# Two-pass cross attention: where the key projection and one maximum stand in TensorE's queue, and the order of VectorE's queue

### What does this kernel compute?

```python
# x (16, 256, 128), ctx (16, 1601, 96), fp32; 16 heads of 64
h = ln(x, g1, be1);  x = attn(h, h, Wq1, Wk1, Wv1, Wo1, bo1) + x
h = ln(x, g2, be2);  x = attn(h, ctx, Wq2, Wk2, Wv2, Wo2, bo2) + x     # "cross"
h = ln(x, g3, be3);  y = h @ Wp + bp
x = y[..., :512] * gelu(y[..., 512:]) @ W2 + b2 + x

def attn(x, ctx, ...):
    q, k, v = x @ Wq, ctx @ Wk, ctx @ Wv        # in heads
    sim = einsum('bihd,bjhd->bhij', q, k) / 8
    return einsum('bhij,bjhd->bihd', softmax(sim), v) @ Wo + bo
```

### What was edited?

In steps 1 to 14 the second half of the next step's keys is projected ahead of the first value group and not behind it. In steps 0 to 14 chunk 3 is issued inside the first value group, between its high and its low part, and not behind the group (and the keys). In VectorE's queue the reduction of chunk 3 comes first, then `key_low`, then the subtraction of group 2, where it was the subtraction, `key_low`, the reduction. No instruction is added or removed.

```diff
-        maxima_at = {"V5": 0, "S1": 1, "S2": 2, "K1": 3, "V1": 4, "V2": 5, "S5": 6, "V3": 7}
+        maxima_at = {"V5": 0, "S1": 1, "S2": 2, "V0": 3, "V1": 4, "V2": 5, "S5": 6, "V3": 7}
...
                     project_k(f, 1, 1)
                     maxima("S2")
-                    values(f, s, 0)
                 else:
                     maxima("S2")
-                    values(f, s, 0)
                     if more:
                         project_k(f, s + 1, 1)
-                maxima("K1")
+                values_high(f, s, 0)
+                maxima("V0")
+                values_low(f, s, 0)
                 score_tiles(f, s, 3)
...
-                cross_low(f, s, 2)
+                maxima(3)
                 if more:
                     key_low(f, s + 1, 1)
-                maxima(3)
+                cross_low(f, s, 2)
```

### What did one profiled run look like?

One profiled execution on the slowest core, in us unless ns is written; L12 is line 12 of the kernel. 1 busy time (PEld: TensorE's weight loads), 2 busy tenths in 40 slices (PEclk: granted clock), 3 DMA queues, 4 the chain that ended last, 5 costly groups with the idle time before them and its releaser, 6 DMA issues.

```text
span 478.9 us, 11925 instructions; the slowest of 8 cores (477.1 to 478.9 us)
## 1 busy us (share of the span) xinstructions
PE 450.1 (94%) x4726; PEld 388.7 (81%) x4726; DVE 343.1 (72%) x501; ACT 333.4 (70%) x485; POOL 331.3 (69%) x356
## 2 busy tenths in 40 slices
PE   7899999999889999999999999999999999999997
PEld 7789998877678887878787888888787878787787
DVE  3797778876777867776777767677768777676435
ACT  3588887766666777677777767777777777776773
POOL 4458989374968667775879996875778484954561
PEclk9999999999999999999999999999999999999999
DMA  7946003300000000000000000000000000000000
GB/s 163 200 93 98 1 1 94 95 3 1 1 0 3 1 2 1 2 2 1 1 1 1 1 1 3 1 1 1 1 1 1 1 2 1 2 2 1 1 1 22
DMA packets 15793, 9.79 MB, mean 20 GB/s; under 512 B 11260, under 2 KB 14460, under 8 KB 15740
## 3 DMA queue, kind: packets, MB, share of 16 engines
q1 hardware_dynamic: 15308, 8.90, 9.1%
q10 hardware_dynamic: 432, 0.14, 0.2%
HBM read 8.77 MB, written 0.26 MB: 19 GB/s over the span
## 4 chain that ended last, share of the span: by engine, by line
PE 75%; DVE 14%; issue 5%; ACT 4%; DMA 1%; POOL 0%; DVEq 0%; POOLq 0%
PE psO L693 20%; PE psA L623 7%; PE psB L623 7%; PE psM L693 5%; PE psS L567 5%; DVE mx L1268 4%; DVE K2L L1253 4%; PE psB L721 3%; PE psS L731 3%; PE psB L534 3%; ACT K2H L1043 3%; PE psA L534 3%; PE psA L598 2%; DVE osb L1326 2%; DVE osb L1324 2%
## 5 line engine op out<-in xcount | busy, mean ns | idle before, releaser
L1781 POOL TENSOR_TENSOR XL<-XF,XH 124x1024 fp32r<-124x1024 f32 x64 | 153.2, 2397 | 41.9 <-ACT XH L1099 41.5
L1268 DVE TENSOR_REDUCE mx<-psS 128x2 f32<-128x804 f32 x125 | 124.2, 994 | 65.2 <-PE psS L567 65.2
L693 PE MATMUL psO<-XH,cvH 64*97 64x512 f32 x208 | 68.1, 401 | 10.3 <-DVE osb L1326 10.3
L1098 ACT ACTIVATE XF<-psA 124x1024 f32<-124x1024 f32 (+1 forms) x56 | 54.0, 965 | 30.8 <-PE psA L623 30.7
L1314 DVE TENSOR_TENSOR XL<-XF,XH 124x1024 fp32r<-124x1024 f32 (+1 forms) x48 | 64.4, 1370 | 13.8 <-ACT XH L1099 13.8
L1098 ACT ACTIVATE XF<-psB 124x1024 f32<-124x1024 f32 (+1 forms) x56 | 54.0, 965 | 28.7 <-PE psB L623 28.7
L693 PE MATMUL psM<-XH,cvH 60*97 60x512 f32 (+1 forms) x208 | 68.6, 403 | 0.0
L693 PE MATMUL psM<-XL,cvH 60*97 60x512 f32 (+1 forms) x208 | 66.1, 391 | 0.0
L693 PE MATMUL psO<-XL,cvH 64*97 64x512 f32 x208 | 66.1, 391 | 0.0
L693 PE MATMUL psM<-XH,cvL 60*96 60x512 f32 (+1 forms) x208 | 66.1, 391 | 0.0
L693 PE MATMUL psO<-XH,cvL 64*96 64x512 f32 x208 | 65.9, 390 | 0.0
(11 more groups left out here) (253 smaller groups left out, 1252.5 us busy)
## 6 DMA issues: line engine op xcount, KB each, us to landing
c_in<-in_ctxN SPq DMA_DIRECT2D x2, 558.0 KB
wvo<-in_wo SPq DMA_DIRECT2D x1, 512.0 KB, 11.8
raw_a<-in_wo SPq DMA_DIRECT2D x2, 256.0 KB, 8.1
raw_b<-in_wqT SPq DMA_DIRECT2D x2, 256.0 KB, 5.4
raw_b<-in_wkT SPq DMA_DIRECT2D x4, 128.0 KB, 4.3
raw_b<-in_wkT SPq DMA_DIRECT2D x8, 64.0 KB, 3.4
wqk<-in_wp SPq DMA_DIRECT2D x1, 512.0 KB, 6.2
cA_in<-in_ctxT SPq DMA_DIRECT2D x2, 200.5 KB
```

The lines of the kernel that those rows point to most:

```text
L693: done = mm(bank[0:w, :].rearrange("p (h q) -> p h q", h=2), v[r, k, 0:w], tile_of(probs, r, i), start=first and g == 0 and i == 0, stop=l ...
L1098: nc.scalar.activation(group_of(XF[b], g), src, ACT.Exp).then_inc(f.exp_done, 1)
L1268: nc.vector.tensor_reduce(mx[:, :, :].rearrange("p (h t) c -> p h t c", h=2)[:, :, c % NT, c // NT], halves(max_bank(s, c))[:, :, 0:SW], A ...
L1781: nc.gpsimd.tensor_tensor(lo, full, f32(hi), ALU.subtract).then_inc(f.pp_rdy, 1)
```

### How long did it take before?

| | before |
|---|---|
| time, median of 3 | 481.16 us (480.69 to 481.68) |
| profiled execution | 480.99 us; span 478.9 us |
| spans of the 8 cores | 477.1 to 478.9 us, granted clock 1.0 on all |
| TensorE matmul busy | 450.1 us (94%) |
| VectorE busy | 343.1 us (72%) |
| ScalarE busy | 333.4 us (70%) |
| GpSimd busy | 331.3 us (69%) |
| chain that ended last | PE 75%, DVE 14%, issue 5%, ACT 4% |

### What did the forecast say?

TensorE was taken to bound the cross steps; 0.68 + 0.34 us idle per step, up to 1.15 between starts, over fourteen steps gave 14.3 to 16.1 us, step 0 perhaps 0.4 more; 15.7 taken: 465.5 us, range 462.5 to 470.5 us.

### What happened to the run time?

Change in run time: -3.0%.

The changed kernel takes 466.66 us (466.16 to 467.19, median of 4 runs) against 481.42 us for the kernel before in the same comparison: a ratio of 0.9696, 95% interval 0.9679 to 0.9713. That is 14.76 us less; the forecast was 15.7 us less. Two medians further down hold one run with one die at a lowered granted clock (515.24 us with the keys' move taken out, 509.88 us of the kernel before beside VectorE's order alone) and would be 473.01 and 481.17 us without it; ratios and intervals leave such runs out.

A forecast was written before the change was run, and what follows sets the result against it.

The forecast's parts named there:

- The keys fill the first wait: Ahead of the first value group: keys run during TensorE's wait for VectorE's sum, cutting it from 0.78 to about 0.1 us.
- The second wait goes whole: At chunk 4: the reduction of chunk 3 goes ahead of the subtractions, so all 0.34 us of idle per step disappears.
- The feared way: VectorE's queue: delayed group 2 subtraction holds up chunk 4's reduction, then chunk 5; over 1.1 us lost per step, near 483 us.
- one step's gain times fourteen: Cross steps: 1.02 us of idle per step, up to 1.15 between matmul starts, times fourteen gives 14.3 to 16.1 us.
- The two shares: Per-step gain on TensorE: 0.68 us from the wait for the sums, 0.34 us from the wait at chunk 4.

### Why the prediction came out nearly right

**Main cause.** TensorE bounds the cross steps and idled twice in each: about 10.3 us in all for VectorE's sum of psO and psM ahead of the first value group, and 6.4 us ahead of score chunks for VectorE's reductions, of which 4.6 us stood at chunk 4 of steps 1 to 14, for the reduction of chunk 3, and 1.3 us once in step 0. The change took 9.6 us of the first and 5.5 us of the second away, and the span fell by 14.6 us. The two are independent and add up: with the key projection moved alone the kernel took 474.59 us (6.5 us less than its 481.04), with VectorE's new order alone 473.25 us (8.0 us less than its 481.25), and both together save 14.76 us. By the length of a common step: 21.96 us before, 21.41 and 21.38 with either one, about 20.87 with both.

**The keys fill the first wait: right in kind.** The prediction had the keys begin 3.25 us behind the start of the second score group, when the exponential of group 1 frees their buffer (in the step read, at 296.35), and cover the time at which the sums are ready. In the changed kernel they begin 3.26 us behind it (285.98 to 289.24) and end after the sums. With everything but this move in place the 10.3 us wait came back, 473.35 us. What the prediction left of the wait, about 0.1 us, was too little: between the two matmuls of chunk 2 and the keys TensorE stands about 0.3 us for the buffer, in no row of waits.

**The second wait goes whole: right, and by VectorE's order, not by where TensorE sends the chunk.** The prediction gave the reason as the reduction standing behind two subtractions. With TensorE's new order and VectorE's old one the kernel took 474.30 us, with 6.6 us of that wait; with VectorE's order alone the wait fell to 1.6 us. Sending chunk 3 behind the value group and not inside it gave 467.23 us, no difference beyond the intervals. So of the three parts of the change two carry the gain.

**The feared way did not come in a common step, and came in step 10.** The prediction's strongest objection was that the subtraction of group 2, now last of the three, would hold up the reduction of chunk 4 and through it chunk 5, with 0.1 us to spare. In a common step there were 0.4 us: that reduction ended at 295.77, chunk 5 started at 296.18. A part of the margin is that the subtraction itself got shorter, 1.47 us here instead of 1.77. In step 10 VectorE has four short instructions for the feed-forward part (L1549 and L1554) between the subtraction and the reduction of chunk 4, and the margin was gone; the changed kernel:

```profile
335.14 1.46 DVE L1314 TENSOR_TENSOR XL<-XF,XH 124x1024 fp32r<-124x1024 f32 x1
336.52 0.47 DVE L1549 BATCH_NORM_STATS2 ff_stats<-xacc 128x6 f32<-128x128 f32 x2
...
337.31 0.96 DVE L1268 TENSOR_REDUCE mx<-psS 128x2 f32<-128x804 f32 x1
```

```profile
338.32 0.45 PE L567 MATMUL psS<-K2H,qH 64*128 64x402 f32 x2
```

The reduction ended at 338.27, chunk 5 followed at 338.32, 7.86 us behind chunk 2, where the other steps of the changed kernel have 7.39 to 7.48. The step gained 0.71 us. With VectorE's order alone the same step gained nothing (22.04 us, before 22.00).

**The step that was off: one step's gain times fourteen.** The prediction took 1.02 to 1.15 us for a step and multiplied it by all of steps 1 to 14. The length per step was about right: 21.96 to 20.87 is 1.09 us, and the mean of the twelve steps other than 6 and 10 is 1.12 us (the step that was read was one of 22.13 us, a little longer than the common one). But step 6 gained 0.03 us (22.17 to 22.14). In that step GpSimd has four more instructions (the split of the next batch element's keys), its subtraction of group 3 comes last, and TensorE, no longer late itself, waits 1.13 us for it. With these four instructions moved to the idle end of step 5 the step took 21.04 us and the kernel 464.91 us. The forecast of 15.7 us is 0.9 us above the result, and these two steps hold that and more: twelve steps at 1.12 us, 0.71 us in step 10, 0.03 us in step 6 and 0.55 us ahead of the second step's sums give 14.8 us.

**The two shares were mis-sized, in opposite directions.** The prediction gave the first wait 0.68 us of a step's gain and the second 0.34 us. Alone, the keys' move shortened a common step by 0.55 us and VectorE's order by 0.58 us. The first was too high, as it was read from a step in which the first value group stood 1.18 us behind chunk 2, where the other steps of the kernel before have 1.02 to 1.07. The second was too low, as 0.34 us is the idle time that the profile gives by modelled ends: in the kernel before, chunk 4 starts 0.73 us behind the last value matmul (301.74 to 302.47), in the changed one 0.22 us (293.90 to 294.12). That the sum came out near what was measured is in part luck.

For the keys alone about 9.5 us were expected and 6.5 came. The expectation was read from that same step of 22.13 us, in which chunk 2 to chunk 4 took 6.61 us (295.86 to 302.47); in a common step it takes less, as 362.04 to 368.50 = 6.46 us in the step of 21.96 us. With the keys alone it took 336.76 to 342.64 = 5.88 us, which is 0.58 us and not 0.7 saved. Three steps gained next to nothing there: step 6 (22.18 us), for GpSimd, and steps 1 and 11 (0.09 and 0.06 us), in which VectorE normalises for 1.54 us ahead of the two subtractions, so that chunk 4 waits 0.77 and 0.79 us for the reduction of chunk 3.

On the busy figures: the Trainium skill, "Perfetto Trace Analysis", Identifying the Most-Contended Engine, holds matmul busy time to be a poor measure of headroom, since matmuls are pipelined, and weight load busy time a better one. Here the time fell by 3.0% while the matmul share rose from 94 to 96% and that of the weight loads from 81 to 86%; which of the two is the better measure these executions do not show.

### What carries over to other kernels?

On an in-order queue, ask of each wait of the bounding engine which independent work already has its buffer free at that moment, and of each late releaser what stands ahead of it in its own queue: here one order on TensorE and one on VectorE each paid about 0.55 us in a common step, and neither needed the other. Before a gain is multiplied by the number of steps, look at the steps with extra work on the other engines: what the bounding engine's lateness had hidden there shows once it is early (GpSimd in step 6), and a margin that holds in the common step can be used up there (VectorE in step 10). And size a wait by the distance between starts, over several steps, not by the idle time of one row.

### What did the runs show of the hardware that was not expected?

VectorE's subtraction of group 2 (two SBUF inputs, 124 x 1024) took 1.77 to 1.84 us in 11 of its 15 rows of steps 1 to 15 in the kernel before (1.31 or 1.49 us in the others), and 1.22 us in 13 of 15 with VectorE's order alone. GpSimd in the kernel before, one step:

```profile
296.40 2.39 POOL L1781 TENSOR_TENSOR XL<-XF,XH 124x1024 fp32r<-124x1024 f32 x1 [0.19 <-ACT XH L1099]
298.73 1.29 POOL L1650 CAST wkH<-w2raw 128x128 fp32r<-128x128 f32 x1
299.96 0.29 POOL L1650 CAST wkE<-w2raw 128x128 fp32r<-128x128 f32 x1
```

and VectorE beside it:

```profile
298.09 1.77 DVE L1314 TENSOR_TENSOR XL<-XF,XH 124x1024 fp32r<-124x1024 f32 x1 [0.41 <-ACT XH L1099]
```

VectorE's instruction starts 0.70 us before GpSimd's subtraction ends (298.79) and ends 1.07 us after it; GpSimd's next cast of a 128 x 128 tile takes 1.29 us, where its twin takes 0.29, and ends 0.16 us after VectorE's. So each seems to stand still while the other runs. In the changed kernel VectorE's subtraction falls among GpSimd's short instructions, and the median of the wkH cast went from 1285 to 289 ns, while that of the wstH cast went from 289 to 941 ns. With VectorE's order alone it starts 0.01 us ahead of GpSimd's subtraction for wstL (297.21 and 297.22): it takes 1.22 us, and GpSimd's takes 1.53 us instead of 0.46.

The Trainium skill, "SBUF — State Buffer", SBUF: two separate sides, states that VectorE (in an instruction with two SBUF inputs) and GpSimd (in one that reads SBUF) take one shared pair of ports as an exclusive lock for a whole instruction. These rows fit that. What of the gain comes from the shorter subtraction was not measured by itself.
